# Cross attention on one core: probabilities turned by VectorE and moved by on-chip transfers, in place of TensorE transposes

## The chip, the core and the metric

The kernel runs on one core of a Trainium2 chip. The metric is the device time of one execution in microseconds. Three timed executions of the kernel before took 3097.6, 3097.79 and 3099.24 us (median 3097.79).

## The reference, cut to what matters

The program is one layer of a perceiver: cross attention, a self attention whose weights are normalised over rows and columns 20 times, and a top-1 mixture of eight experts, each behind a layer norm and added to x. Only the first part is touched.

```python
# x (8, 128, 512); ctx (8, 2048, 512); 16 heads of 64
q = einsum('btd,dhk->bthk', layernorm(x), Wq) + bq
k = einsum('bsd,dhk->bshk', ctx, Wk) + bk
v = einsum('bsd,dhk->bshk', ctx, Wv) + bv
scores = einsum('bshk,bthk->bhts', k, q / 8)
probs = softmax(scores, axis=-1)            # per batch and head: 128 tokens x 2048 keys
attn = einsum('bhts,bshk->bthk', probs, v)
x = x + einsum('bthk,hkd->btd', attn, Wo) + bo
```

All is float32. The kernel splits operands into a rounded high part (type fp32r) and the rest, the low part, and multiplies high by high, high by low and low by high.

## The kernel before, in words

The program has stages: `prepare` (queries, split weights), `cross_attention`, `self_attention`, `experts`. The change lies in `cross_attention` (L59 to L591), where five engines each run an instruction list of their own, written out by hand and tied together by semaphores.

The work is a loop over 8 batches, 4 groups of 4 heads, and 4 slots `j` per head. In each slot TensorE (PE) does three things. `weigh(b, h, j-1)` multiplies a quarter (512 keys) of the probabilities of the running head with the values (L374, four matmuls into `o_ps`). `transpose(b, h, j)` turns the next quarter, four 128x128 blocks, keys onto partitions (L361, PSUM tile `probsT_ps`). `fill` makes a sixteenth of the keys and values of the next group (24 or 12 matmuls, L308 for values, L316 for keys): heads 0 and 1 of a group carry value fills, heads 2 and 3 key fills. In slot 1 `score(b, h+1)` makes the scores of the next head (L346, L350). `fill` waits until the fill two slots earlier has left its PSUM bank.

ScalarE (ACT) copies each turned quarter from PSUM as its high part (L467), copies the output sum at slot 0 (L455), makes the exponentials of the next head in four chunks of 512 keys (L448), two in slot 2 and two in slot 3, and takes the high part of each fill (L434, L439). VectorE (DVE) subtracts to get the low part of the turned quarter (L560), adds the two halves of the output (L541), sums rows (L546, L550), takes the maxima of the scores in slot 1 (L535), and the low part of each fill (L520, L527). `weigh` waits for the low part of its quarter (`pt_lo`), and for slot 0 also for the copy of the last head's output, since there is one output bank.

The context of the next batch is loaded from DRAM by SyncE (SP) in pieces of 128 bytes into two staging buffers (L177, 8 pairs of tiles of four DMAs), turned in 32x32 blocks by VectorE (L513), rounded by ScalarE (L428), and its low part made by GpSimd (POOL, L271), one pair per slot in slots 45 to 53 of the 64 slots of a batch. GpSimd does nothing else in the loop.

SP's list holds, per head, the store of the output halves (`o_store`, L237), the load of q (L159), and after three of four heads the weights of a later group (L164, L169). All its DMAs go to one queue. In the last group of the last batch there are no fills; the same four heads run alone, and SP loads what the next stage needs (`early_loads`, L214 to L233).

Of the kernel before, what the change touches and what calls it, by code (L numbers as in the profile page):

```python
# [58 lines left out]
def cross_attention(nc, ctx, wk_split, wv_split, q_split, bk, ident, o_parts, row_scale, shared, key_space, first, early, xo, x_bv, aw, used,  # L59
# [10 lines left out]
    NS, NW = 2, ST // 2  # L70
# [23 lines left out]
    with es:  # L94
# [3 lines left out]
        stage = sb("ctx_stage", [P, NS, DT, 8, 32], F32)  # L98
# [9 lines left out]
        probsT = sb("probsT", [P, 2, 4, 2, P], F32R)  # L108
# [9 lines left out]
        pT = ps("probsT_ps", [P, 4, P], F32)  # L118
        pO = ps("o_ps", [P, 512], F32)

        bias_in = sem("bias_in")
        ctx_in = [sem(f"ctx_in{n}") for n in range(NS)]
# [11 lines left out]
        transposed = sem("transposed")  # L134
# [17 lines left out]
        def turned_bank(alone, j):  # L152


            return pJ[:, 0, :].rearrange("p (k t) -> p k t", k=4) if alone and j % 2 else pT[:, :, :]
# [17 lines left out]

        def ctx_load(sp, b, w):
            rows = ctx[b, 2 * P * w:2 * P * w + 2 * P, :].rearrange("(c i) (t g j) -> g i t c j", i=32, g=4, j=32)
            for g in range(4):
                sp.dma_start(stage[32 * g:32 * g + 32, w % NS, :, :, :], rows[g]).then_inc(ctx_in[w % NS], 16)  # L177

        @block.sync
        def _(sp):  # L180
            def batch(b, last):
                if not last:
                    for w in range(NS):
                        ctx_load(sp, b + 1, w)
                for g in range(XG):
                    more = not (last and g == XG - 1)
                    for i in range(4):
                        h = 4 * g + i
                        if last and g == XG - 1:
                            early_loads(b, i)  # L190
                        for j in range(4):
                            for w in () if last else ctx_pairs(16 * g + 4 * i + j):
                                if w + NS < NW:
                                    sp.wait_ge(ctx_turned, NW * b + w + 1)
                                    ctx_load(sp, b + 1, w + NS)
                            if j == 1 and h > 0:
                                o_store(b, h - 1)
                            if j == 1 and more:

                                sp.wait_ge(scored, 16 * b + h + 1)  # L200
                                q_load(sp, b + 1 if g == 3 else b, (g + 1) % XG, i)
                        if i and not (last and g >= 2):
# [11 lines left out]
            def early_loads(b, i):  # L214
                if i == 0:
# [4 lines left out]
                    for n in range(2):  # L220
                        early.u_load(sp, o_parts, n)
                    sp.dma_start(early.xo[:, :, :], xo.rearrange("(a u) k d -> (u k) a d", u=2)).then_inc(early.xo_in, 16)
                    sp.wait_ge(scale_out, 16 * batches)
                    with nc.allow_non_contiguous_dma(reason="one number per token and head; the bias, once"):
                        sp.dma_start(early.rs[:, 0:B - 1, :], row_scale[0:B - 1].rearrange("b t h -> t b h")).then_inc(early.rs_in, 16)
                        sp.dma_start(early.xbv[:, :], x_bv.rearrange("(a u) k -> (u k) a", u=2)).then_inc(early.xo_in, 16)
                    for n in range(3):
                        sp.dma_start(early.w[:, n, :, :], aw[n].rearrange("(t p) d -> p t d", p=P)).then_inc(early.w_in, 16)
                if i >= 2:
# [27 lines left out]
            wk_load(sp, 1, 1)  # L257
            for b in range(batches - 1):
                batch(b, False)
# [5 lines left out]
        @block.gpsimd  # L265
        def _(pool):
            for b in range(batches - 1):
                for w in range(NW):

                    pool.wait_ge(ctx_hi_done, NW * b + w + 1)  # L270
                    nc.gpsimd.tensor_tensor(ctx_lo[:, :, pair_cols(w)], ctx_raw[:, :, pair_cols(w)],  # L271
                                            ctx_hi[:, :, pair_cols(w)].bitcast(F32), ALU.subtract).then_inc(ctx_lo_done, 1)
            for b in range(2):
                early.add(nc, pool, b)

        @block.tensor
        def _(pe):
# [76 lines left out]
            def transpose(b, h, j, alone):  # L354
                pe.wait_ge(exped, 64 * b + 4 * h + j + 1)
                if alone and 4 * h + j > 16 * (XG - 1):
                    pe.wait_ge(pt_lo, 64 * b + 4 * h + j - 1)
                elif h or j:
                    pe.wait_ge(pt_lo, 64 * b + 4 * h + j)
                for k in range(4):  # L360
                    last = nc.tensor.transpose(turned_bank(alone, j)[:, k, :], probs[:, P * (4 * j + k):P * (4 * j + k) + P], ident[:, :])  # L361
                last.then_inc(transposed, 1)

            def weigh(b, h, j):
# [3 lines left out]
                if j == 0:  # L368
                    pe.wait_ge(o_copied, 16 * b + h + 1)

                    pe.wait_ge(fill_lo, PER * b + (24 if g == 0 else PRO + 16 * g - 8))
                for k in range(4):
                    s = 4 * j + k
                    last = nc.tensor.matmul(pO[:, 0:2 * P], values[:, g % 2, s, i, :],  # L374
                                            probsT[:, j % 2, k, :, :].rearrange("p n t -> p (n t)"),
# [5 lines left out]
            def batch(b, last):  # L381
                for g in range(XG):
# [3 lines left out]
                    for i in range(4):  # L386
                        h = 4 * g + i
                        for j in range(4):
                            m = 16 * g + 4 * i + j
                            if not more:  # L390
                                transpose(b, h, j, True)
# [4 lines left out]
                            if more:  # L396
                                transpose(b, h, j, False)
                            if j == (1 if more else 0) and (more or i < 3):
                                score(b, h + 1)
# [19 lines left out]
        def _(act):  # L419
# [23 lines left out]
            def exp(b, h, c):  # L443

                act.wait_ge(maxed, 16 * b + h + 1)
                if h:
                    act.wait_ge(transposed, 64 * b + 4 * (h - 1) + c + 1)
# [4 lines left out]
            def copy_o(b, h):  # L452
                act.wait_ge(weighed, 64 * b + 4 * h + 4)
                act.wait_ge(o_added, 16 * b + h + 1)
                nc.scalar.copy(o_copy[:, :], pO[:, 0:2 * P]).then_inc(o_copied, 1)  # L455

            def batch(b, last):
                for g in range(XG):
                    more = not (last and g == XG - 1)
                    for i in range(4):  # L460
                        h = 4 * g + i
                        for j in range(4):
                            m = 16 * g + 4 * i + j
                            act.wait_ge(transposed, 64 * b + 4 * h + j + 1)
                            if h or j > 1:
                                act.wait_ge(weighed, 64 * b + 4 * h + j - 1)
                            nc.scalar.copy(probsT[:, j % 2, :, 0, :], turned_bank(not more, j)).then_inc(pt_hi, 1)  # L467
                            if j == 0 and h:
                                copy_o(b, h - 1)
                            if more or i < 3:  # L470
                                for c in ((), (), (0, 1), (2, 3))[j] if more else ((), (0, 1), (2,), (3,))[j]:
# [31 lines left out]
        def _(dve):  # L503
# [6 lines left out]
            def turn_ctx(b, w):  # L510
                dve.wait_ge(ctx_in[w % NS], 64 * (NW // NS * b + w // NS + 1))
                dve.wait_ge(filled, ctx_free(b, w))
                nc.vector.transpose(ctx_raw[:, :, pair_cols(w)], stage[:, w % NS, :, :, :].rearrange("p t c j -> p t (c j)")  # L513
                                    ).then_inc(ctx_turned, 1)
# [37 lines left out]
            def batch(b, last):  # L552
                for g in range(XG):
                    more = not (last and g == XG - 1)
                    for i in range(4):
                        h = 4 * g + i
                        for j in range(4):
                            m = 16 * g + 4 * i + j
                            dve.wait_ge(pt_hi, 64 * b + 4 * h + j + 1)
                            nc.vector.tensor_tensor(probsT[:, j % 2, :, 1, :], turned_bank(not more, j),  # L560
                                                    probsT[:, j % 2, :, 0, :].bitcast(F32),
                                                    ALU.subtract).then_inc(pt_lo, 1)
# [4 lines left out]
                            if j == (1 if more else 0) and (more or i < 3):  # L567
                                maxima(b, h + 1)
                            if more:
# [10 lines left out]
            for no, turn, n in FIRST_ORDER:  # L580
# [7 lines left out]
                fill_lo_vk(no, n % 2, 0, n // 4, n % 4)  # L588
            for b in range(batches - 1):
# [1344 lines left out]
def perceiver(nc, x, ctx_1024, xWq, xbq, xWk, xbk, xWv, xbv, xWo, xbo, aWq, abq, aWk, abk, aWv, abv, aWo, abo,  # L1934
# [6 lines left out]
    row_scale = scratch("row_scale", [B, P, XH])  # L1941
    buf = scratch("expert_rows", [E * CAP + TOK, D])
    ybuf = scratch("expert_results", [E * CAP, D])
    used = []
    with nc.sbuf_tensor("ident", [P, P], F32) as ident:
# [9 lines left out]
        cross_attention(nc, ctx_1024, wk_split, wv_split, q_split, xbk, ident, o_parts, row_scale, shared, key_space, first, early, xWo, xbv,  # L1955
# [39 lines left out]
```

## Time and profile before

| | |
|---|---|
| median of three runs | 3097.79 us |
| profiled execution | 3096.98 us, span of its instructions 3095.3 us |
| TensorE matmul busy | 2934.3 us (95%) |
| VectorE, ScalarE, GpSimd busy | 1641.1, 1457.1, 226.8 us |
| DMA | 252.77 MB, mean 82 GB/s |

Times are microseconds unless marked ns. PE is TensorE's matmuls and PEld its weight loads, which run beside them; matmuls overlap each other, so the distance from the start of one group to the start of the next tells more than busy time. A releaser is what ended an engine's wait. "To landing" is the time from the issue of a DMA to its completion.

### The profile page before, as it was taken

To read this page: it belongs to the slowest core of one execution; us is meant where nothing else is said; L and a number is where in the kernel's file an instruction comes from. 1 tells how busy PE (TensorE), PEld (TensorE's weight loads), DVE (VectorE), ACT (ScalarE), POOL (GpSimd) and SP (SyncE) were. 2 spreads that over 40 slices of the span, in tenths; PEclk is the share of its full clock that TensorE was granted. 3 is DMA by queue.
4 is the path that set the end of the run, shared out by engine and by line. 5 is a ranking of instruction groups with operands and counts; after the bars stand their busy time and mean duration, and the time that the engine had idled before them with its cause. 6 is when DMAs were issued, how large, how long until landed. Compare 5 with 4: busy or idle time off the path is not lost. (4 is left out here: it accounts for less than half of the span.)

```text
span 3095.3 us, 55859 instructions
## 1 busy us (share of the span) xinstructions
PE 2934.3 (95%) x22926; PEld 2558.7 (83%) x22926; DVE 1641.1 (53%) x2582; ACT 1457.1 (47%) x2998; POOL 226.8 (7%) x128
## 2 busy tenths in 40 slices
PE   6899999999999999999999999999979969989997
PEld 5888888888888888888888888888854759879996
DVE  6455655665565656556555655665543475530001
ACT  3455655565565556555555655655541261111110
POOL 0000200020020002002000200100014020110001
PEclk9999999999999999999999999999989955689998
DMA  8411421142142114214211421321163010328651
GB/s 339 118 40 40 89 58 47 38 87 54 41 79 68 38 45 82 61 38 82 52 54 43 83 52 48 68 52 41 38 161 58 1 52 0 110 87 315 243 200 63
DMA packets 451989, 252.77 MB, mean 82 GB/s; under 512 B 253485, under 2 KB 401101, under 8 KB 451268
## 3 DMA queue, kind: packets, MB, share of 16 engines
q1 hardware_dynamic: 449924, 237.27, 28.6%
q10 hardware_dynamic: 576, 8.39, 0.6%
q0 software_dynamic: 1280, 4.20, 0.4%
q8 instruction: 147, 2.41, 0.3%
q14 instruction: 62, 0.51, 0.1%
HBM read 215.09 MB, written 34.70 MB: 81 GB/s over the span
## 5 line engine op out<-in xcount | busy, mean ns | idle before, releaser
L308 PE MATMUL fills<-wv_group,ctxT_hi 128*128 128x256 f32 x4096 | 777.8, 285 | 4.0 <-DMA wv_group<-wv_split 4.0
L316 PE MATMUL fills<-ctxT_hi,wk_pairs 128*128 128x512 f32 x2048 | 703.6, 405 | 0.8 <-DVE keys L527 0.8
L308 PEld LDWEIGHTS fills<-wv_group,ctxT_hi 128*128 128x128 f32 x4096 | 645.1, 189 | 27.0 <-issue 22.3
L527 DVE SCALAR_TENSOR_TENSOR keys<-fills,bk,keys 64x512 fp32r<-64x512 f32 x512 | 383.9, 750 | 389.2 <-ACT keys L439 385.5
L308 PE MATMUL fills<-wv_group,ctxT_lo 128*128 128x256 f32 x2048 | 572.4, 280 | 0.0
L439 ACT ACTIVATE keys<-fills,bk 64x512 fp32r<-64x512 f32 x512 | 349.9, 683 | 402.5 <-PE fills L316 399.2
L316 PEld LDWEIGHTS fills<-ctxT_hi,wk_pairs 128*128 128x128 f32 x2048 | 385.3, 188 | 101.2 <-issue 23.9
L316 PE MATMUL fills<-ctxT_lo,wk_pairs 128*128 128x512 f32 x1024 | 401.2, 392 | 0.0
L374 PE MATMUL o_ps<-probsT,values 128*128 128x256 f32 x2048 | 346.3, 292 | 48.1 <-DVE probsT L560 42.2
L308 PEld LDWEIGHTS fills<-wv_group,ctxT_lo 128*128 128x128 f32 x2048 | 386.9, 189 | 0.0
L374 PEld LDWEIGHTS o_ps<-probsT,values 128*128 128x128 f32 x2048 | 285.7, 191 | 117.6 <-DVE probsT L560 109.8
L560 DVE TENSOR_TENSOR probsT<-probsT_ps,probsT 128x512 fp32r<-128x512 f32 x504 | 347.0, 688 | 67.1 <-ACT probsT L467 59.2
L520 DVE TENSOR_TENSOR values<-fills,values 128x512 fp32r<-128x512 f32 x256 | 176.5, 690 | 368.4 <-ACT values L434 368.1
L434 ACT CAST values<-fills 128x512 fp32r<-128x512 f32 x256 | 150.3, 587 | 456.1 <-PE fills L308 456.1
L448 ACT ACTIVATE probs<-scores,neg_max 128x512 f32<-128x512 f32 x512 | 348.8, 690 | 12.4 <-DVE neg_max L535 10.0
L467 ACT CAST probsT<-probsT_ps 128x512 fp32r<-128x512 f32 x504 | 295.7, 587 | 99.2 <-PE probsT_ps L361 93.3
L361 PE MATMUL probsT_ps<-ident,probs 128*128 128x128 f32 x2016 | 303.2, 273 | 3.8 <-DVE keys L527 3.0
L535 DVE TENSOR_REDUCE neg_max<-scores 128x1 f32<-128x2048 f32 x128 | 292.3, 2284 | 15.3 <-PE scores L350 15.2
L271 POOL TENSOR_TENSOR ctxT_lo<-ctxT_raw,ctxT_hi 128x1024 fp32r<-128x1024 f32 x56 | 134.3, 2399 | 1889.6 <-ACT ctxT_hi L428 1889.6
L361 PEld LDWEIGHTS probsT_ps<-ident,probs 128*128 128x128 f32 x2016 | 233.5, 141 | 4.7 <-DVE keys L527 3.4
L316 PEld LDWEIGHTS fills<-ctxT_lo,wk_pairs 128*128 128x128 f32 x1024 | 193.5, 189 | 33.2
L1876 ACT ACTIVATE f_h<-f_ph,e_b1T 128x161 f32<-128x161 f32 x128 | 50.6, 395 | 224.0 <-PE f_ph L1836 223.9
(212 smaller groups left out, 2874.9 us busy)
## 6 DMA issues: line engine op xcount, KB each, us to landing
e_w<-in_L_ffn_W SPq DMA_DIRECT2D x64, 1024.0 KB, 9.4
wv_group<-wv_split SPq DMA_DIRECT2D x64, 512.0 KB, 4.8
wk_pairs<-wk_split SPq DMA_DIRECT2D x128, 256.0 KB, 3.3
ctx_stage<-in_ctx SPq DMA_DIRECT2D x224, 128.0 KB, 4.0
q<-q_split SPq DMA_DIRECT2D x256, 64.0 KB, 2.7
q_split<-p_qb SPq DMA_DIRECT2D x16, 512.0 KB, 6.7
o_parts<-o_half SPq DMA_DIRECT2D x128, 64.0 KB, 2.6
a_ua<-o_parts SPq DMA_DIRECT2D x32, 256.0 KB, 5.5
```

Of the source, the lines that this page charges most:

```text
L308: last = nc.tensor.matmul(pJ[:, bank[0], 256 * k:256 * k + 256], c[:, t, s:s + P], wv[:, w, t, :], start=t + n == 0, stop=t == DT - 1 and ...
L316: last = nc.tensor.matmul(pJ[:, bank[0], :], wk[:, p, w, t, :], c[:, t, 512 * j:512 * j + 512], start=t + n == 0, stop=t == DT - 1 and n == 2)
L361: last = nc.tensor.transpose(turned_bank(alone, j)[:, k, :], probs[:, P * (4 * j + k):P * (4 * j + k) + P], ident[:, :])
L374: last = nc.tensor.matmul(pO[:, 0:2 * P], values[:, g % 2, s, i, :], probsT[:, j % 2, k, :, :].rearrange("p n t -> p (n t)"), start=s == 0 ...
L434: nc.scalar.copy(values[:, g % 2, n:n + 2, :, 0:DK], pJ[:, bk_, :].rearrange("p (s h k) -> p s h k", s=2, h=4)).then_inc(fill_hi, 1)
L439: last = nc.scalar.activation(keys[hi_rows(j), x, 512 * j:512 * j + 512], pJ[DK * a:DK * a + DK, bk_, :], ACT.Identity, bias=bk_sb[hi_rows ...
L448: nc.scalar.activation(probs[:, 512 * c:512 * c + 512], pS[:, 512 * c:512 * c + 512], ACT.Exp, bias=neg_max[:, h % 2:h % 2 + 1], accum_out ...
L467: nc.scalar.copy(probsT[:, j % 2, :, 0, :], turned_bank(not more, j)).then_inc(pt_hi, 1)
L520: nc.vector.tensor_tensor(values[:, g % 2, n:n + 2, :, DK:2 * DK], pJ[:, bk_, :].rearrange("p (s h k) -> p s h k", s=2, h=4), values[:, g ...
L527: last = nc.vector.scalar_tensor_tensor(out=keys[lo_rows(j), x, 512 * j:512 * j + 512], in0=pJ[DK * a:DK * a + DK, bk_, :], scalar=bk_sb[h ...
L535: nc.vector.tensor_reduce(neg_max[:, h % 2:h % 2 + 1], pS[:, :], AX.X, ALU.max, negate=True).then_inc(maxed, 1)
L560: nc.vector.tensor_tensor(probsT[:, j % 2, :, 1, :], turned_bank(not more, j), probsT[:, j % 2, :, 0, :].bitcast(F32), ALU.subtract).then_ ...
```

## The change

Per head, VectorE turns the probabilities in two halves of 1024 keys with a 32x32 block transpose (`turn_probs`). It reads every fourth number, so that after it each partition holds, for four partitions of the target, 256 numbers each in a row. SP waits for that and issues four DMAs, SBUF to SBUF, of 32 source partitions to 128 target partitions (`probs_move`). ScalarE rounds the quarter from there into a high part in SBUF, GpSimd subtracts to get the low part in place. The four TensorE transposes per slot, their PSUM bank and VectorE's subtraction go. TensorE does `score` before `weigh` in slot 1, the output sum has two PSUM banks, and the exponentials sit one slot earlier. The context of the next batch is first copied DRAM to DRAM into the order that the turn needs (`ctx_move`, 32 DMAs over heads 0 to 10) and then loaded in eight DMAs of 512 KB from slot 45 on and turned in place. In the last group, the loads for the next stage are spread over the slots.

```diff
+        turned = sb("probs_turned", [P, 4, 8, 32], F32)
+        probsT = sb("probsT", [P, 3, 4, 8, 32], F32R)
+        pO = ps("o_ps", [P, 2, 512], F32)
+        def raw_half(n): return 1 + n % 2
+        def quarter(part, j): return probsT[:, part, :, 4 * (j % 2):4 * (j % 2) + 4, :]
+        def ctx_move(sp, b, n):
+            w, g = n // 4, n % 4
+            rows = ctx[b, 2 * P * w:2 * P * w + 2 * P, :].rearrange("(c i) (t g j) -> g i t c j", i=32, g=4, j=32)
+            sp.dma_start(ctx_runs[b - 1, w, 32 * g:32 * g + 32, :, :, :], rows[g]).then_inc(ctx_moved, 16)
+        def ctx_load(sp, b, w):
+            sp.wait_ge(filled, ctx_free(b - 1, w))
+            sp.dma_start(ctx_raw[:, :, pair_cols(w)], ctx_runs[b - 1, w].rearrange("p t c j -> p t (c j)")).then_inc(ctx_in[w], 16)
+        def probs_move(sp, n):
+            sp.wait_ge(probs_turned, n + 1)
+            if n >= 2:
+                sp.wait_ge(weighed, 2 * n - 2)
+            for g in range(4):
+                sp.dma_start(probsT[:, raw_half(n), g, :, :].bitcast(F32), turned[32 * g:32 * g + 32, :, :, :]).then_inc(probs_in[n % 2], 16)
 SP, per slot j of head h:
+   slots 45 to 48:  ctx_load of two pairs (after ctx_moved)
+   j == 0:  probs_move(32 * b + 2 * h + 1); move_ctx(h, 0); move_ctx(h, 1)
    j == 1:  o_store(b, h - 1); q_load
+   j == 2:  probs_move(32 * b + 2 * h + 2); move_ctx(h, 2)
    after the head:  wv_load or wk_load, once the head's last fill is done
 TensorE:
-   transpose(b, h, j): four 128x128 transposes per slot
+   slot 1: score(b, h + 1), then weigh(b, h, 0), then fill
+   weigh: o_copied of one head earlier; raw = raw_half(2 * h + j // 2), probsT[:, 0:raw + 1:raw, :, 4 * (j % 2) + k, :]
 ScalarE, per slot:
-   act.wait_ge(transposed, ...); copy(probsT[:, j % 2, :, 0, :], turned_bank(not more, j))
+   act.wait_ge(probs_in[n % 2], 64 * (n // 2 + 1)); copy(quarter(0, j), quarter(raw_half(n), j))
-   exponentials: ((), (), (0, 1), (2, 3))[j]
+   exponentials: ((), (0,), (1, 2), (3,))[j]
 GpSimd, per slot:
+   pool.wait_ge(pt_hi, ...); tensor_tensor(quarter(raw_half(n), j), quarter(raw_half(n), j), quarter(0, j), ALU.subtract)
+   then the low part of one context pair, in its slots
 VectorE:
-   tensor_tensor(probsT[:, j % 2, :, 1, :], turned_bank, probsT[:, j % 2, :, 0, :], ALU.subtract)   per slot
+   def turn_probs(b, h, f):   # slot 2: f = 0, slot 3: f = 1, of the next head, ahead of the fill's low part
+       n = 32 * b + 2 * h + f
+       dve.wait_ge(exped, 2 * n + 2)
+       if n:
+           dve.wait_ge(probs_in[(n - 1) % 2], 64 * ((n - 1) // 2 + 1))
+       nc.vector.transpose(turned[:, :, :, :], probs[:, 1024 * f:1024 * f + 1024].rearrange("p (c j a) -> p a c j", c=8, j=32, a=4)
+                           ).then_inc(probs_turned, 1)
```

## Rows read from the trace of the kernel before

**Rows 1.** Stretches: us, busy us (instructions) by engine, clock, DMA share, GB/s.
```profile
695.00:969.00 274.00, 268.98 (x1789) 233.84 (x1790) 165.27 (x232) 156.07 (x312) 19.17 (x8) 1.00 0.26 58
2270.00:2310.00 40.00, 26.45 (x150) 20.67 (x149) 21.23 (x32) 18.52 (x45) 4.74 (x2) 0.84 0.97 230
```
**Rows 2.** Timeline, TensorE, one slot with scores: start, length, what.
```profile
1003.01 0.64 PE L374 MATMUL o_ps<-probsT,values 128*128 128x256 f32 x4
1003.49 0.60 PE L361 MATMUL probsT_ps<-ident,probs 128*128 128x128 f32 x4
1003.84 1.17 PE L346 MATMUL scores<-keys,q 128*128 128x512 f32 x4
...
1005.61 0.51 PE L316 MATMUL fills<-ctxT_hi,wk_pairs 128*128 128x512 f32 x1
...
1008.49 0.64 PE L374 MATMUL o_ps<-probsT,values 128*128 128x256 f32 x4
```
**Rows 3.** Timeline, TensorE, the scores of three heads running.
```profile
712.81 1.18 PE L346 MATMUL scores<-keys,q 128*128 128x512 f32 x4
729.42 1.17 PE L346 MATMUL scores<-keys,q 128*128 128x512 f32 x4
746.61 1.17 PE L346 MATMUL scores<-keys,q 128*128 128x512 f32 x4
```
**Rows 4.** Timeline, SyncE, the store that ends a batch, twice.
```profile
420.73 0.43 SPq L212 DMA_DIRECT2D row_scale<-scale  x1
694.99 0.43 SPq L212 DMA_DIRECT2D row_scale<-scale  x1
```
**Rows 5.** Groups by line, whole span: count, busy, mean ns, idle before, releaser.
```profile
L527 DVE SCALAR_TENSOR_TENSOR keys<-fills,bk,keys 64x512 fp32r<-64x512 f32 x512 | 383.9, 750 | 389.2 <-ACT keys L439 385.5
L439 ACT ACTIVATE keys<-fills,bk 64x512 fp32r<-64x512 f32 x512 | 349.9, 683 | 402.5 <-PE fills L316 399.2
L448 ACT ACTIVATE probs<-scores,neg_max 128x512 f32<-128x512 f32 x512 | 348.8, 690 | 12.4 <-DVE neg_max L535 10.0
L467 ACT CAST probsT<-probsT_ps 128x512 fp32r<-128x512 f32 x504 | 295.7, 587 | 99.2 <-PE probsT_ps L361 93.3
L535 DVE TENSOR_REDUCE neg_max<-scores 128x1 f32<-128x2048 f32 x128 | 292.3, 2284 | 15.3 <-PE scores L350 15.2
L520 DVE TENSOR_TENSOR values<-fills,values 128x512 fp32r<-128x512 f32 x256 | 176.5, 690 | 368.4 <-ACT values L434 368.1
L271 POOL TENSOR_TENSOR ctxT_lo<-ctxT_raw,ctxT_hi 128x1024 fp32r<-128x1024 f32 x56 | 134.3, 2399 | 1889.6 <-ACT ctxT_hi L428 1889.6
L513 DVE STREAM_TRANSPOSE ctxT_raw<-ctx_stage 128x1024 f32<-128x1024 f32 x56 | 69.7, 1244 | 38.9 <-DMA ctx_stage<-in_ctx 38.3
L428 ACT CAST ctxT_hi<-ctxT_raw 128x1024 fp32r<-128x1024 f32 x56 | 58.7, 1049 | 0.2
L541 DVE TENSOR_TENSOR o_half<-o_copy 128x128 f32<-128x128 f32 x128 | 37.9, 296 | 6.6 <-DMA o_parts<-o_half 5.2 <-ACT o_copy L455 1.2
L1387 DVE TENSOR_TENSOR s_c<-s_c 128x32 f32<-128x32 f32 x76 | 15.5, 204 | 2.6
L996 POOL TENSOR_TENSOR x<-x,a_xbo 128x512 f32<-128x512 f32 x8 | 10.1, 1268 | 1.7 <-DVE a_xbo L1020 1.7
L1387 DVE TENSOR_TENSOR s_c<-s_c 128x64 f32<-128x64 f32 x2 | 0.5, 249 | 0.1
```
**Rows 6.** SyncE's output stores, 700 to 880 us: issue ns min/median/max, and landing.
```profile
L237 SPq DMA_DIRECT2D o_parts<-o_half x10: 325/325/326, 711.0 to 862.7; - x10
...
DMA to landing us min/median/max: 1.5/1.5/4.0
```
**Rows 7.** The same of the context loads.
```profile
L177 SPq DMA_DIRECT2D ctx_stage<-in_ctx x3: 677/916/940, 699.7 to 701.3; - x3
...
DMA to landing us min/median/max: 4.3/4.4/4.6
```
**Rows 8.** SyncE's loads of q, 700 to 880 us.
```profile
L159 SPq DMA_DIRECT2D q<-q_split x22: 444/592/929, 702.3 to 863.6; - x22
```

More of the change, by code:

```diff
@@ L150, in lo_rows, with raw_half, quarter @@
             return hi_rows(j + 1)
-        def turned_bank(alone, j):
-            return pJ[:, 0, :].rearrange("p (k t) -> p k t", k=4) if alone and j % 2 else pT[:, :, :]
+        def raw_half(n):
+            return 1 + n % 2
+        def quarter(part, j):
+            return probsT[:, part, :, 4 * (j % 2):4 * (j % 2) + 4, :]
         def q_load(sp, b, g, i):
@@ L181, in batch, with move_ctx @@
             def batch(b, last):
-                if not last:
-                    for w in range(NS):
-                        ctx_load(sp, b + 1, w)
+                def move_ctx(h, k):
+                    n = 3 * h + k
+                    if not last and n < 4 * NW:
+                        ctx_move(sp, b + 1, n)
                 for g in range(XG):
@@ L212, in batch, with early_scales, early_loads @@
                     sp.dma_start(row_scale[b, :, :], scale[:, :]).then_inc(scale_out, 16)
-            def early_loads(b, i):
-                if i == 0:
+            def early_scales(b):
+                sp.wait_ge(scale_out, 16 * batches)
+                with nc.allow_non_contiguous_dma(reason="one number per token and head; the bias, once"):
+                    sp.dma_start(early.rs[:, 0:B - 1, :], row_scale[0:B - 1].rearrange("b t h -> t b h")).then_inc(early.rs_in, 16)
+                    sp.dma_start(early.xbv[:, :], x_bv.rearrange("(a u) k -> (u k) a", u=2)).then_inc(early.xo_in, 16)
+            def early_loads(b, i, j):
+                if (i, j) == (0, 1):
                     sp.wait_ge(filled, PRO + PER * b + 16 * XG - 16)
@@ L219, in early_loads @@
                         sp.wait_ge(o_out[n], 128 * 2 + 16)
-                    for n in range(2):
-                        early.u_load(sp, o_parts, n)
+                    early.u_load(sp, o_parts, 0)
+                if (i, j) == (0, 2):
+                    early.u_load(sp, o_parts, 1)
+                if (i, j) == (1, 1):
                     sp.dma_start(early.xo[:, :, :], xo.rearrange("(a u) k d -> (u k) a d", u=2)).then_inc(early.xo_in, 16)
[L223 to L226, printed above, removed]
+                if (i, j) == (1, 2):
                     for n in range(3):
                         sp.dma_start(early.w[:, n, :, :], aw[n].rearrange("(t p) d -> p t d", p=P)).then_inc(early.w_in, 16)
-                if i >= 2:
+                if i >= 2 and j == 3:
                     sp.wait_ge(early.added, i - 1)
@@ L266, in _, with probs_lo, lo_ctx @@
         def _(pool):
[L267 to L274, printed above, removed]
+            def probs_lo(b, h, j):
+                n = 2 * h + j // 2
+                pool.wait_ge(pt_hi, 64 * b + 4 * h + j + 1)
+                nc.gpsimd.tensor_tensor(quarter(raw_half(n), j), quarter(raw_half(n), j).bitcast(F32), quarter(0, j).bitcast(F32),
+                                        ALU.subtract).then_inc(pt_lo, 1)
+            def lo_ctx(b, w):
+                pool.wait_ge(ctx_hi_done, NW * b + w + 1)
+                nc.gpsimd.tensor_tensor(ctx_lo[:, :, pair_cols(w)], ctx_raw[:, :, pair_cols(w)],
+                                        ctx_hi[:, :, pair_cols(w)].bitcast(F32), ALU.subtract).then_inc(ctx_lo_done, 1)
+            for b in range(batches):
+                for h in range(XH):
+                    for j in range(4):
+                        probs_lo(b, h, j)
+                        for w in () if b == batches - 1 else ctx_pairs(4 * h + j, 1):
+                            lo_ctx(b, w)
+                    if b == batches - 1 and h in (XH - 3, XH - 2):
+                        early.add(nc, pool, h - (XH - 3))
         @block.tensor
@@ L352, in score @@
                 last.then_inc(scored, 1)
[L354 to L362, printed above, removed]
             def weigh(b, h, j):
@@ L389, in batch @@
                             m = 16 * g + 4 * i + j
-                            if not more:
-                                transpose(b, h, j, True)
+                            if j == (1 if more else 0) and (more or i < 3):
+                                score(b, h + 1)
                             if j:
@@ L558, in batch @@
                             m = 16 * g + 4 * i + j
[L559 to L562, printed above, removed]
+                            if b == 0 and m == 0:
+                                turn_probs(0, 0, 1)
                             if j == 0 and h:
```

74 lines of the change are left out of this document (41 added, 33 removed).

## The prediction

> **What bounds the kernel now.** I read busy time by stretch first. In the 274 us of one batch of cross attention TensorE is busy for 269, at full clock, while VectorE is busy for 165, ScalarE for 156 and GpSimd for 19, and the DMA engines for 0.26 of the time [rows 1]. So this stage, eight such batches or some 70% of the span, is set by the length of TensorE's list, and the reader should see there what a slot costs. In the timeline of one slot, from start to start: weigh 0.48 us, four transposes 0.35, scores 1.77, fill 2.88 [rows 2]. A head is four slots and one set of scores: 4 x (0.48 + 0.35 + 2.88) + 1.77 = 16.6. The scores of successive heads lie 16.6 apart where the head carries value fills and 17.2 where it carries key fills [rows 3]; the 0.6 is TensorE waiting for VectorE's low parts. Mean 16.9. A batch from store to store takes 274.3, or 17.14 per head [rows 4], so the slots in which the next context is made ready cost 0.24 x 16 = 3.8 us per batch on top.
>
> **What the change removes.** The transposes stand on TensorE's path with nothing beside them: 4 x 0.35 = 1.4 us per head. Without them a head is 15.2 us at least. This holds for 124 heads, all but the four of the last group, which have no fills.
>
> **What it adds.** First the way of one half of the probabilities. It is turned by VectorE, at a time t, and brought to its partitions in a time D, from the end of the turn to the last landing.
>
> For t, the turn of the context has the same operation and size and takes 1.24 (L513, [rows 5]), but reads its numbers side by side. The new one reads every fourth float. The only row with a step is L1387, which reads and writes every third float: 45 ns more for 32 more numbers, 1.41 ns each, where side by side it is (2284 - 690) / 1536 = 1.04 (L535 and L520, [rows 5]). I scale the excess of 0.37 by 4/3, as the step is a third longer: 1.53 ns, 1024 numbers and 0.18 fixed (1.24 less 1024 x 1.04) give t = 1.75, an estimate between that row and the next value. The lower end is 1.24, the upper end two steps per number, 1.24 + 1024 x 1.04 ns = 2.3.
>
> For D no row shows a transfer from SBUF to SBUF. Four DMAs are issued one after another; an issue on SyncE takes between 0.33 (output store) and 0.59 (load of q) [rows 6, 8]. A small store from SBUF lands 1.5 after its issue [rows 6]; this one is twice as large, for which I add 0.2. With 0.59, as q's rows are 1 KB long like these: 3 x 0.59 + 1.5 + 0.2 = 3.5. Lower end 3 x 0.33 + 1.7 = 2.7; upper end the landing of the context loads, 4.4 [rows 7], behind three issues: 5.4.
>
> The buffer `turned` is single. VectorE's turn of the second half waits until the first half has landed, and behind that wait stand the low part of the fill, the output's sum, the next maxima and the next turn. That makes a ring from one first turn to the next: D, the second turn, low part of the fill of slot 3, output and row sums, low part of the fill of slot 0, maxima, first exponential chunk, high part of the fill of slot 1, then either its low part (key fills) or the rounding of a quarter and the second chunk (value fills), and the turn. Durations from [rows 5]: key low part 1.50 (two of 0.750), key high part 1.37 (two of 0.683), value low part 0.69, value high part, like any 128x512 copy of ScalarE, 0.59, maxima 2.28, chunk 0.69, output sum 0.30, and for the two tiny row sums 0.20 each. Without D and t:
> value head after value head 6.9; key after value 0.69 + 0.70 + 1.50 + 2.28 + 0.69 + 1.37 + 1.50 = 8.7; key after key 9.5; value after key 7.7.
> With D + 2t = 3.5 + 3.5 = 7.0 the ring takes 13.9, 15.7, 16.5 and 14.7. TensorE's own 15.2 is longer in the first and last. Mean over a group: (15.2 + 15.7 + 16.5 + 15.2) / 4 = 15.65. Saved: (16.9 - 15.65) x 124 = 155 us.
>
> GpSimd's low part of a quarter: the nearest row, 128x512 floats, is 1.27 (L996, [rows 5]); four per head fill a third of it. In key heads the way from fill to the weigh after next is 1.37 + 0.59 + 1.27 = 3.23 against 3.36 (a weigh and a fill), so about 0.2 late with the hand-overs, which the ring covers in my sum; if it is gone, a key head costs 15.4. The low part taken off VectorE (four of 0.69) is replaced by two turns: no relief. The second output bank and the new order of score and weigh cost nothing: TensorE does the same work in between, and no wait is added.
>
> SyncE: per head eight moves at 0.59, three context moves like L177 at 0.92, store 0.33, q 1.18 and weights about 1.2, 10.4 of 15.65 us. A move that waits holds back the store, q and the weights, all needed a head or more later. ScalarE's new wait for a half holds back its copy of the output and the high part of a fill; in the ring the half lands before that fill is done. Traffic: 32 halves of 0.52 MB, 4.2 MB written and 4.2 loaded is 25 MB more per batch; at 58 / 0.26 = 223 GB/s [rows 1] that is 113 us, so a share of about 0.7 of 250. Room, but with queueing.
>
> The context slots: a slot with a context pair puts 0.59 (high part of the fill), 1.05 (L428), then 2.40 and 1.27 on GpSimd in line before the weigh, 5.3 against 3.36 in slots without scores; six such slots, and what is late in one is made up in the next, so 3 x 2 = 6, and 2 for moves behind the 512 KB loads: 8 per batch instead of 3.8, 4 x 7 = 28 lost. If GpSimd ran beside it, nothing.
>
> The last group: the queues are full there already, 0.97 at 230 GB/s [rows 1]. Seven halves of 0.52 MB more take 16 us. The first head waits once for a move, t and D less what stands beside them: 3.
>
> Sum: -155 + 28 + 16 + 3 = -108. The profiled execution took 3097.0 (span 3095.3 and 1.7 around it), 0.8 under the median: 2989, so **2990** against the median.
>
> **Rivals.** *The turn is slow.* If the step of four floats costs two reads' time, t = 2.3 and D + 2t = 8.1: 15.2, 16.8, 17.6, 15.8, mean 16.35, saved 0.55 x 124 = 68 less 47: **3077**. For it: the strided row is already slower than side by side; against it: that row is short, two instances of one size. The Trainium skill, page "SBUF — State Buffer", section "Door 1: The DMA port swizzle", says that SBUF is read in lines of 16 bytes, that two hits per line are needed for full rate and that an access which crosses to a new line is penalised; four floats are one line, so by that rule every read crosses, and this rival's time is what a halved rate would give. No row here shows a 16-byte step. Chance 0.25.
>
> *The transfers come late*, the slower side. One mechanism: the four DMAs of a half stand in the one queue behind weights, context moves and each other, and VectorE waits for them in the ring with all its work behind. At D = 5.4, t = 1.75: 15.8, 17.6, 18.4, 16.6, mean 17.1, 0.2 x 124 = 25 lost, 47 as above, and 7 x 1.9 = 13 in the last group: **3182**. It decides from D = 4.8, where the mean is 16.5 and the gain of 47 just pays the rest. For it: context loads land in 4.4 [rows 7]. Against it: moves are issued one to two slots after the weights, and the queues are idle for most of a head now [rows 1]. Chance 0.22.
>
> *TensorE stays the only bound.* t = 1.24, D = 2.7: the longest ring is 14.7, heads take 15.2 and 15.4, 1.6 x 124 = 198 less 47: **2946**. For it: L513's row. Chance 0.15.
>
> **How the numbers follow.** Forecast 0.38, slow turn 0.25, late 0.22, only TensorE 0.15. The range goes from 2925 (the last rival with a context stretch as dear as before, 28 less, is 2918) to 3190 (the late rival at its price); what is left out are both surprises together. No change is within 0.2%, 6 us, about what a measurement of this kernel can tell. The slow turn's margin is only 20 us, so of its 0.25 I count 0.15 as faster, 0.05 as the same and 0.05 as slower. Faster: 0.38 + 0.15 + 0.15 = 0.68; the same 0.05; slower 0.22 + 0.05 = 0.27.
>
> **What would show it.** Transposes of probabilities gone from TensorE; the turn's mean at 1.24, 1.75 or 2.3; its landing, from the four issues, at 2.7 to 3.5 or over 4.8; scores 15.2 apart in value heads and about 16 in key heads; VectorE waiting for the DMA in key heads. Wrong would be: scores 17 apart, TensorE waiting for GpSimd or ScalarE for most of the loss, or a last group well over 56 us (40 now, [rows 1]).

## The result and the profile after

The changed kernel takes 3282.15 us (median of four; before 3097.69 on the same chip): ratio 1.0597, interval 1.0581 to 1.0613. It is 6% slower; 2990 was forecast, and the range ended at 3190. The profiled execution has a span of 3283.7 us.

The whole loss lies in cross attention. Its last batch ended at 2310 us before and at 2499 after, and the stages behind keep their lengths. From store to store the six middle batches take 294.3 us on average, against 274.3 [rows 4]; the forecast was 258.4 (16 x 15.65 + 8).

The page of the changed kernel: TensorE's busy time, the costliest groups that the change touches (busy, mean ns, then idle time before and what ended it), and the moves:

```profile
PE 2828.2 (86%) x20878; PEld 2413.6 (74%) x20878; DVE 1831.3 (56%) x2326; ACT 1439.3 (44%) x2998; POOL 881.7 (27%) x640
...
L307 POOL TENSOR_TENSOR probsT<-probsT 128x512 fp32r<-128x512 f32 x512 | 657.5, 1287 | 1610.1 <-ACT probsT L504 1608.1
L557 DVE STREAM_TRANSPOSE probs_turned<-probs 128x1024 f32<-128x1024 f32 x256 | 523.4, 2044 | 535.4 <-DMA probsT<-probs_turned 491.9
...
L414 PE MATMUL o_ps<-probsT,values 128*128 128x256 f32 x2048 | 377.5, 309 | 231.4 <-POOL probsT L307 230.7
...
L395 PE MATMUL scores<-keys,q 128*128 128x512 f32 x512 | 161.0, 442 | 92.4 <-issue 86.0
...
probsT<-probs_turned SPq DMA_DIRECT2D x1024, 128.0 KB, 2.7
```

TensorE lost its transposes, yet its share fell from 95% to 86%: it waits 231 us for GpSimd's low part and 92 before scores. GpSimd is the engine that came last there, and for the scores the page names none ("issue"); neither is yet the cause. The row that matters is L557: a turn takes 2.04 us, and VectorE stands 492 us before turns until the moves land.

One batch, and the last group, from its last fill to its last weigh, by stretch (columns as in [rows 1]; the third line is the last group of the kernel before):

```profile
744.00:1033.00 289.00, 254.02 (x1539) 214.73 (x1539) 189.31 (x200) 153.77 (x312) 101.02 (x72) 0.96 0.54 128
...
2428.90:2497.90 69.00, 28.21 (x92) 19.89 (x92) 27.31 (x24) 19.79 (x47) 24.71 (x18) 0.58 0.80 200
...
2265.70:2309.30 43.60, 27.76 (x156) 21.98 (x156) 22.47 (x33) 19.91 (x46) 4.74 (x2) 0.84 0.96 225
```

Against [rows 1] TensorE is busy for 254 of 289, not 269 of 274, at a mean clock of 0.96. The last group takes 69.0 us instead of 43.6, 25 more; 19 more (16 + 3) were forecast.

The timeline of VectorE in a key head of the changed kernel shows the ring itself:

```profile
854.45 2.03 DVE L557 STREAM_TRANSPOSE probs_turned<-probs 128x1024 f32<-128x1024 f32 x1
856.50 1.51 DVE L571 SCALAR_TENSOR_TENSOR keys<-fills,bk,keys 64x512 fp32r<-64x512 f32 x2
861.17 2.03 DVE L557 STREAM_TRANSPOSE probs_turned<-probs 128x1024 f32<-128x1024 f32 x1 [3.16 <-DMA probsT<-probs_turned]
863.24 1.52 DVE L571 SCALAR_TENSOR_TENSOR keys<-fills,bk,keys 64x512 fp32r<-64x512 f32 x2
864.79 0.29 DVE L585 TENSOR_TENSOR o_half<-o_copy 128x128 f32<-128x128 f32 x1
...
865.38 1.51 DVE L571 SCALAR_TENSOR_TENSOR keys<-fills,bk,keys 64x512 fp32r<-64x512 f32 x2
866.92 2.29 DVE L579 TENSOR_REDUCE neg_max<-scores 128x1 f32<-128x2048 f32 x1
...
873.10 2.03 DVE L557 STREAM_TRANSPOSE probs_turned<-probs 128x1024 f32<-128x1024 f32 x1
```

The first turn ends at 856.48, the second starts at 861.17: D is 4.69 here. Over the 129 turns that wait so its median is 4.75 and its mean 5.01. SyncE issues four moves in 2.52 us, and the last lands 2.7 after its own issue:

```profile
856.50 2.52 SPq L195 DMA_DIRECT2D probsT<-probs_turned  x4
```

The scores of one group in TensorE's timeline:

```profile
795.02 2.04 PE L395 MATMUL scores<-keys,q 128*128 128x512 f32 x4 [3.18 <-issue]
811.80 1.08 PE L395 MATMUL scores<-keys,q 128*128 128x512 f32 x4
828.38 1.08 PE L395 MATMUL scores<-keys,q 128*128 128x512 f32 x4
844.13 1.08 PE L395 MATMUL scores<-keys,q 128*128 128x512 f32 x4
864.86 1.16 PE L395 MATMUL scores<-keys,q 128*128 128x512 f32 x4 [1.60 <-issue]
```

Four heads take 69.8 us, 17.5 each; the second and third group of a batch take 70.6 on average over the six middle batches. The ring of the prediction with the measured sizes, D + 2t = 4.75 + 4.08 = 8.83, gives 15.7 + 17.5 + 18.3 + 16.5 = 68.0, and with the mean of D, which is what adds up over many heads, 9.1 and 16.0 + 17.8 + 18.6 + 16.8 = 69.2. So the formula holds to 2%, and its two inputs were too small. The 20.7 us before 864.86 is where the ring comes out on TensorE: the scores of a new group need the low part that VectorE made at 863.24, behind the second turn.

### The profile page after: what moved, and what is told of

It reads as the page before. It is cut to its first block and busy times, and to the rows that moved or that the text cites. A ratio compares the mean times of both kernels' runs of the same rounds, so it can differ in the third digit from the quotient of the medians.

```text
span 3283.7 us, 53056 instructions
## 1 busy us (share of the span) xinstructions
PE 2828.2 (86%) x20878; PEld 2413.6 (74%) x20878; DVE 1831.3 (56%) x2326; ACT 1439.3 (44%) x2998; POOL 881.7 (27%) x640
## 5 line engine op out<-in xcount | busy, mean ns | idle before, releaser
L307 POOL TENSOR_TENSOR probsT<-probsT 128x512 fp32r<-128x512 f32 x512 | 657.5, 1287 | 1610.1 <-ACT probsT L504 1608.1
L557 DVE STREAM_TRANSPOSE probs_turned<-probs 128x1024 f32<-128x1024 f32 x256 | 523.4, 2044 | 535.4 <-DMA probsT<-probs_turned 491.9
L357 PEld LDWEIGHTS fills<-wv_group,ctxT_hi 128*128 128x128 f32 x4096 | 663.8, 195 | 33.1 <-DVE keys L571 25.9
L414 PE MATMUL o_ps<-probsT,values 128*128 128x256 f32 x2048 | 377.5, 309 | 231.4 <-POOL probsT L307 230.7
L414 PEld LDWEIGHTS o_ps<-probsT,values 128*128 128x128 f32 x2048 | 297.1, 198 | 349.3 <-POOL probsT L307 318.9
L571 DVE SCALAR_TENSOR_TENSOR keys<-fills,bk,keys 64x512 fp32r<-64x512 f32 x512 | 384.0, 750 | 200.1 <-ACT keys L475 190.7
L365 PEld LDWEIGHTS fills<-ctxT_hi,wk_pairs 128*128 128x128 f32 x2048 | 400.1, 195 | 85.5 <-issue 1.1
L504 ACT CAST probsT<-probsT 128x512 fp32r<-128x512 f32 x512 | 317.9, 622 | 207.3 <-DMA probsT<-probs_turned 205.6
L357 PEld LDWEIGHTS fills<-wv_group,ctxT_lo 128*128 128x128 f32 x2048 | 400.3, 195 | 0.0
L579 DVE TENSOR_REDUCE neg_max<-scores 128x1 f32<-128x2048 f32 x128 | 292.3, 2283 | 18.8 <-PE scores L399 17.3
L395 PE MATMUL scores<-keys,q 128*128 128x512 f32 x512 | 161.0, 442 | 92.4 <-issue 86.0
L564 DVE TENSOR_TENSOR values<-fills,values 128x512 fp32r<-128x512 f32 x256 | 171.9, 672 | 108.6 <-ACT values L470 107.7
L395 PEld LDWEIGHTS scores<-keys,q 128*128 128x128 f32 x512 | 100.1, 211 | 120.8 <-issue 98.4
```

Source lines behind the costliest of these rows:

```text
L307: nc.gpsimd.tensor_tensor(quarter(raw_half(n), j), quarter(raw_half(n), j).bitcast(F32), quarter(0, j).bitcast(F32), ALU.subtract).then_in ...
L357: last = nc.tensor.matmul(pJ[:, bank[0], 256 * k:256 * k + 256], c[:, t, s:s + P], wv[:, w, t, :], start=t + n == 0, stop=t == DT - 1 and ...
L365: last = nc.tensor.matmul(pJ[:, bank[0], :], wk[:, p, w, t, :], c[:, t, 512 * j:512 * j + 512], start=t + n == 0, stop=t == DT - 1 and n == 2)
L395: nc.tensor.matmul(pS[:, 512 * c:512 * c + 512], q[:, i, 0, :], keys[:, i, 512 * c:512 * c + 512], start=True, stop=False)
L414: last = nc.tensor.matmul(pO[:, h % 2, 0:2 * P], values[:, g % 2, s, i, :], probsT[:, 0:raw + 1:raw, :, 4 * (j % 2) + k, :], start=s == 0, ...
L504: nc.scalar.copy(quarter(0, j), quarter(raw_half(n), j).bitcast(F32)).then_inc(pt_hi, 1)
```

## The experiments

Theory: the ring (first turn, landing, second turn, VectorE's other work, first turn of the next head) sets the head, with t and D too large. Rivals: GpSimd's low part, contention with the context copies, TensorE's list and its clock. All ratios are to the kernel before.

**The turn reads side by side.** The exponential does the reordering instead.

```diff
-nc.scalar.activation(probs[:, 512 * c:512 * c + 512], pS[:, 512 * c:512 * c + 512], ACT.Exp, ...
+nc.scalar.activation(probs[:, 1024 * (c // 2):1024 * (c // 2) + 1024].rearrange("p (a c j) -> p a c j", a=4, c=8, j=32)[:, :, 4 * (c % 2):4 * (c % 2) + 4, :],
+                     pS[:, 512 * c:512 * c + 512].rearrange("p (c j a) -> p a c j", c=4, j=32, a=4), ACT.Exp, ...
-nc.vector.transpose(turned, probs[half f].rearrange("p (c j a) -> p a c j", ...))
+nc.vector.transpose(turned, probs[half f].rearrange("p (a c j) -> p a c j", ...))
```

> Changed: the exponential reads the scores with a step and writes the probabilities in the order in which the turn wants them, so that VectorE's turn reads its numbers side by side; everything else is the changed kernel. Ring theory (turn, four moves, wait of VectorE on the single buffer, second turn, VectorE's other work set a head): the turn falls from 2.04 to about 1.24 us, as L513 had it before, D + 2t from 8.7 to 7.1, so a head loses about 1.2 of its 1.6 where the ring binds, 124 x 1.2 = 150: 3130, between 3100 and 3180. Rival, the low part on GpSimd between rounding and weigh is the bound: its chain does not contain the turn, less than 50 us: 3235 to 3282. Rival, the clock alone: idles stay as long, nothing: 3282.

3101.98 us, ratio 1.0013 (1.0 to 1.0025): 180 less. The turn takes 1.24 as expected, and D stays as it was, at 4.76:

```profile
L558 DVE STREAM_TRANSPOSE probs_turned<-probs 128x1024 f32<-128x1024 f32 x256 | 318.5, 1244 | 489.1 <-DMA probsT<-probs_turned 445.6
```

1.6 us less of 2t per head gave 180 us: 113 us of time for each us of D + 2t. The GpSimd rival's 50 is out. But t and D are not the whole loss: with this run's sizes (t 1.24, mean D 5.07) the prediction's own sum gives 3027, and 75 us are left.

**Turned in place.** No second buffer, so VectorE doesn't wait for the landing; ScalarE does, a head later. The edit comes on top of the one above.

```diff
-dve.wait_ge(probs_in[(n - 1) % 2], 64 * ((n - 1) // 2 + 1))
-nc.vector.transpose(turned, ...)
+nc.vector.transpose(probs[:, 1024 * f:1024 * f + 1024], probs[:, 1024 * f:1024 * f + 1024])
 probs_move(sp, n):
-sp.dma_start(probsT[...], turned[32 * g:32 * g + 32, ...])
+sp.dma_start(probsT[...], probs[32 * g:32 * g + 32, 1024 * (n % 2):1024 * (n % 2) + 1024] ...)
 exp(b, h, c):
-act.wait_ge(probs_turned, 32 * b + 2 * (h - 1) + c // 2 + 1)
+act.wait_ge(probs_in[c // 2], 64 * (16 * b + h))
```

> Changed: as in the run with the side-by-side turn, and the turn works in place, with no second buffer. VectorE no longer waits for the landing of the first half before it turns the second; ScalarE's exponential of the next head waits for the landing instead, which is a head later. Ring theory: with D out of VectorE's ring the heads are TensorE's again, 15.2 to 15.6 us, 124 x (17.4 - 15.5) = 235 less: 3045, between 3000 and 3100; the stretch of the context and the last group keep their loss. GpSimd rival: the wait of TensorE for the low part stays, 3200 or more.

3018.32 us, ratio 0.9743 (0.9727 to 0.9759): 84 less again, faster than the kernel before. The turn no longer waits for a landing, and TensorE's wait before scores is 3 us where it was 92:

```profile
L555 DVE STREAM_TRANSPOSE probs<-probs 128x1024 f32<-128x1024 f32 x256 | 318.1, 1243 | 82.3 <-ACT probs L483 78.9
...
L394 PE MATMUL scores<-keys,q 128*128 128x512 f32 x512 | 141.5, 399 | 3.0 <-DVE keys L569 3.0
```

With both edits the ring is gone, and so are 264 us.

**Fewer issues in D.**

```diff
-for g in range(4): sp.dma_start(probsT[:, raw_half(n), g, :, :], turned[32 * g:32 * g + 32, :, :, :])
+for g in range(2): sp.dma_start(probsT[:, raw_half(n), 2 * g:2 * g + 2, :, :], turned[64 * g:64 * g + 64, :, :, :])
...   (the two waits for a half count 32 in place of 64)
```

> Changed: the changed kernel, and a half is brought over by two DMAs of 64 source partitions, not four of 32; the same bytes, but the numbers come to other places, so the weighing is of another order of keys. Theory (D is mostly the issue of four DMAs one after another, 2.52 of 4.65 us): two issues save 1.2 us of D in every turn's wait, 124 x 0.9 = 110 less, 3170, between 3130 and 3220. Rival (the bytes set D, 256 KB land that much later): 3260 to 3290.

3216.53 us, ratio 1.0371 (1.0353 to 1.039): 66 less where the theory expected 110, near the upper end of its range. Two issues went, but a move of 256 KB lands after 3.6 us where one of 128 KB takes 2.7; D's median is 4.41 (mean 4.56 for 5.01). Both the issues and the bytes are in D.

**No context copies.**

```diff
-if not last and n < 4 * NW: ctx_move(sp, b + 1, n)
+if b == 0 and n < 4 * NW: ctx_move(sp, b + 1, n)
...   (ctx_load reads ctx_runs[0, w] in every batch)
```

> Changed: the copies that order the next batch's context in DRAM run for the first context only, and every later batch loads that one; this leaves out the ordering of six contexts. Rival, the copies hold up the moves (one queue, 32 DMAs per batch): D falls from 4.6 to the 3.5 of the forecast in heads 0 to 10, 0.7 a head x 66 and more: 100 us less, 3180. Ring theory: D is the four issues of SyncE (4 x 0.63) and the way of the last DMA, both there without the copies; 0 to 40 us less: 3240 to 3282.

3279.3 us, ratio 1.0565 (1.0535 to 1.0595): no gain, D 4.76. The copies don't hold up the moves.

**GpSimd's part made small**, in the changed kernel:

```diff
-nc.gpsimd.tensor_tensor(quarter(raw_half(n), j), ...)
+nc.gpsimd.tensor_tensor(quarter(raw_half(n), j)[:, 0, 0, :], ...)
```

> Changed: GpSimd makes the low part of 32 of the 512 numbers of a quarter only; this leaves out most of the low part of the probabilities. GpSimd rival (TensorE waits for L307, 319 us by the weight loads and 231 by the matmuls): its 1.29 us falls to about 0.2, the wait goes, 150 us or more less: 3130 or below. Ring theory: GpSimd is only the last link of a chain that is late as a whole; the ring of VectorE keeps its length, 30 to 60 us less from heads where the weigh is first: 3220 to 3250.

3267.05 us, ratio 1.0542 (1.0524 to 1.0559): 15 less, outside both ranges and even under the ring's 30. TensorE's longest wait in the page was hardly a cause.

**Work put back on TensorE**, ahead of the weigh's wait, in the changed kernel:

```diff
+pe.wait_ge(fill_lo, PRO + PER * b + m - 1)
+for k in range(4): nc.tensor.transpose(pJ[:, m % 2, P * k:P * k + P], ident[:, :], ident[:, :])
```

> Changed: the changed kernel with four 128x128 transposes of a constant per slot put back on TensorE, ahead of the weigh's wait, 0.35 us each slot as the kernel before had; their output is overwritten. Ring theory (VectorE's ring of about 17.3 us a head sets the pace, TensorE's 15.2 + 1.4 = 16.6 still fits): -40 to +50: 3240 to 3330; if the idle of TensorE is what lowers its clock, the granted clock rises over 0.915 and the time comes out at the lower end. Rival, TensorE's list is in series with the loss: 124 x 1.4 = 174 more: 3450.

3304.48 us, ratio 1.0673 (1.0655 to 1.0691): 22 more. Of 174 us of work 152 vanish in TensorE's idle time; its list was not the bound. The mean clock rose from 0.915 to 0.931, and the time did not fall.

**Exponentials in the old order**, alone:

```diff
-for c in ((), (0,), (1, 2), (3,))[j]
+for c in ((), (), (0, 1), (2, 3))[j]
```

> Changed: the changed kernel with the exponentials in the order of the kernel before (two chunks in slot 2, two in slot 3), and nothing else. Ring theory: from the maxima to the first turn there were first chunk, high and low part of slot 1's fill (0.69 + 1.37 + 1.50 in key heads, 0.69 + 0.59 + 0.62 + 0.69 in value heads); now there are two chunks (1.56): 2.0 and about 1.0 shorter, and half of it is left where another link takes over: 124 x 0.75 = 95 less: 3190, between 3120 and 3250. Rival: the exponentials a slot later make all behind them late, 3300 or more.

3262.71 us, ratio 1.0535 (1.0517 to 1.0552): 20 less where 95 was expected, outside the range that I gave. VectorE's waits before turns show why the shorter chain is no gain here:

```profile
DVE probs_turned L557 <- DMA probsT<-probs_turned: 488.0, 130, 8.3
...
DVE probs_turned L557 <- ACT probs L484: 142.9, 118, 3.4
```

The wait for the landing is as long as before (491.9), and 100 us of waiting for the exponentials have come in beside it (142.9, where the changed kernel has 41.8).

**The low part ahead of the turn**, in the changed kernel:

```diff
+fill_lo_vk(...)
 turn_probs(b, h + 1, ...)
-fill_lo_vk(...)
```

> Changed: the changed kernel, and VectorE makes the low part of a slot's fill ahead of that slot's turn, not behind it. Theory of the missed dependency: the scores of a group's first head need the keys' low parts of slot 3 two heads on, and these stand behind the second turn and its wait for the landing; TensorE waits there 31 times, 92 us in all, and runs at half clock afterwards. Ahead of the turn they are done in time: 90 to 130 us less, 3150 to 3190. Theory of the ring alone (D and two turns set the pace, the low part is one more link in either place): 0 to 30 less, 3250 to 3285.

3442.6 us, ratio 1.1115 (1.1095 to 1.1135): both theories missed, 160 slower. TensorE's waits before scores went as expected, from 92 us to 3, and came back doubled before the weigh:

```profile
PE o_ps L414 <- POOL probsT L307: 462.6, 240, 9.6
...
L395 PE MATMUL scores<-keys,q 128*128 128x512 f32 x512 | 142.8, 402 | 3.0 <-DVE keys L571 3.0
```

Now a turn waits for the fill of its own slot. VectorE's waits ahead of the fills' low parts grow from 298 us (107.7 and 190.7 in the changed kernel) to 647, so that the moves start later:

```profile
DVE values L564 <- ACT values L470: 344.9, 193, 6.2
DVE keys L571 <- ACT keys L475: 301.7, 159, 4.0
```

So this run alone does not tell whether the scores' wait was a cause of its own. The in-place run speaks against it: its edits touch only the ring, and that wait went with it.

**In place, and exponentials in the old order** (the three diffs of the side-by-side turn, the turn in place and the old order together):

> Changed: as the in-place turn, and ScalarE makes the exponentials in the order of the kernel before (two chunks in slot 2, two in slot 3) and not one slot earlier. Theory: in key heads of the in-place run the first chunk waits for the maxima and holds back the high part of slot 1's fill (836.48, though the fill ends at about 835.2), and so the rounding, GpSimd's low part and the weigh of slot 2, for which TensorE waits 1.33 us (839.90). With the chunk behind, this wait falls to about 0.1: key heads 16.4 to 15.2, 62 x 1.2 = 75 less: 2943, between 2920 and 2970. Rival: the later exponentials make the turns and so the landings late, the wait moves to the first weigh of a head: 3000 to 3050.

2938.92 us, ratio 0.9489 (0.9473 to 0.9505), 79 less than in place alone. In the in-place run ScalarE's timeline of a key head has the cause, a chunk that waits for the maxima ahead of a high part whose fill is done:

```profile
835.67 0.69 ACT L483 ACTIVATE probs<-scores,neg_max 128x512 f32<-128x512 f32 x1 [3.39 <-DVE neg_max L577]
...
836.48 1.38 ACT L474 ACTIVATE keys<-fills,bk 64x512 fp32r<-64x512 f32 x2
837.88 0.62 ACT L504 CAST probsT<-probsT 128x512 fp32r<-128x512 f32 x1
```

GpSimd then starts at 838.57 and the weigh at 839.90, after 1.33 us of waiting. The same edit was worth 20 us under the ring and 79 without it.

**The same extra work in that kernel** (the diff of the work put back on TensorE on top):

> Changed: the in-place kernel with late exponentials, and the same four constant transposes per slot ahead of the weigh's wait as in the run with extra work; their output is overwritten. If TensorE's list sets the pace there, as the forecast had it, 124 x 1.4 = 174 more, less what falls into the waits for GpSimd that are left (about 110): 3020 to 3110. Rival, another engine still sets it, as in the changed kernel where the same work cost 22: 2940 to 2980.

3091.88 us, ratio 0.9976 (0.9966 to 0.9986): 153 of the 174 more. TensorE's list is the bound again, and its scores lie 16.6 apart as in [rows 3]:

```profile
829.23 1.09 PE L394 MATMUL scores<-keys,q 128*128 128x512 f32 x4
...
845.79 1.08 PE L394 MATMUL scores<-keys,q 128*128 128x512 f32 x4
```

**Context rounded ahead of the fill**, on top of the exponentials' old order:

```diff
+for w in ctx_pairs(m, 1): hi_ctx(b, w)
 fill_hi_vk(...)
-for w in ctx_pairs(m, 1): hi_ctx(b, w)
```

> Changed: as the run with the late exponentials, and ScalarE's rounding of a context pair stands ahead of the high part of the same slot's fill, not behind it. Theory: in the context slots two causes add up, ScalarE's 1.05 us between the fill's high part and the next quarter's rounding, and GpSimd's 2.4 us before its 1.29; the first goes, as ScalarE waits 2 to 3 us for the fill there, the second starts earlier; 8 slots x 0.7 x 7 batches = 40 less than the run without it: 2905. Rival, GpSimd alone sets these slots (3.7 us against TensorE's 3.2): 10 or less.

2918.09 us, ratio 0.9419 (0.9403 to 0.9434), the fastest full version: 21 less, half of what was expected. A batch takes 247.7 on average, and in one TensorE is busy nearly throughout:

```profile
650.00:897.00 247.00, 241.72 (x1541) 207.38 (x1539) 174.32 (x202) 155.21 (x314) 101.92 (x73) 0.99 0.62 150
```

**Small GpSimd part, there** (the diff of GpSimd's small part on top):

> Changed: the run with late exponentials and early context, and GpSimd makes the low part of 32 of a quarter's 512 numbers only; this leaves out most of the low part of the probabilities. Theory: with VectorE's ring gone, what TensorE still waits for is GpSimd (91 us, most in the context slots, where 1.29 + 2.4 exceed TensorE's 3.2): 40 to 90 less, 2830 to 2880, where the same edit in the changed kernel gave 15. Rival, those waits belong to ScalarE's rounding ahead of it: 20 or less.

2876.51 us, ratio 0.9281 (0.9265 to 0.9298): 42 less, against 15 in the changed kernel. TensorE's wait for GpSimd goes from 90.8 to 66.5 us, which is 24 of the 42; where the other 18 come from was not followed.

## Why the prediction was wrong, step by step

- **Transposes removed.** Right: they were priced at 1.4 us a head, 174 in all, and putting the same work back where TensorE is the bound costs 153. That this is close to the forecast's net gain of 155, which had the ring in it, is chance.
- **The turn, t = 1.75.** Too small: 2.04, inside its bounds. The row that it was scaled from (a step of three, 32 numbers) understated a step of four: (2.04 - 0.18) / 1024 is 1.82 ns per number, 1.75 times the 1.04 side by side. The Trainium skill, page "SBUF — State Buffer", section "Door 1: The DMA port swizzle", says that an access which crosses to a new 16-byte line pays. The trace agrees with the direction (2.04 us for 1.24). The page gives no size; the halving was my own reading, and its t of 2.3 is too much.
- **D = 3.5.** Too small by 1.25 (by 1.5 in the mean), and the step that failed most, as 2t is too small by only 0.6: the issues were nearly right (0.63 each for 0.59), but the landing takes 2.7, not the 1.7 taken from a small store to DRAM. The middle of its bounds, 4.05, would have been nearer.
- **The ring.** Right as a mechanism. D + 2t is 8.83 instead of 7.0, and 9.1 with the mean D. By the prediction's own formula a head then takes 17.3 us, not 15.65: 124 x 1.65 = 205 of the 292 us by which the time was missed. So the state that the rival of late transfers needed (8.9) came about, by D and t together, and it was priced 100 us too low. The sum with these sizes is 3195, just past the end of the range; the rest is what the sum left out.
- **The rest, some 87 us**, lies in terms that the sum had at nothing or too low. From scores to scores, the four groups of a middle batch take 73.3, 70.8, 70.3 and 80.1 us on average, where the ring with the measured sizes gives 69.2.

  The 1.4 us in the second and third group sit in the last key head and go with TensorE's clock. The ring was added up with the scores and fills at full clock, and the clock falls after TensorE's idle time. Two stretches of the changed kernel (columns as above; 0.57 is the mean clock of a stretch partly at 1.2, partly at 2.4 GHz):

```profile
852.50:856.00 3.50, 1.24 (x8) 1.00 (x8) 3.05 (x3) 3.44 (x8) 1.27 (x1) 1.00 0.07 19
856.00:860.00 4.00, 4.00 (x13) 3.14 (x12) 1.97 (x3) 1.54 (x4) 1.28 (x1) 0.57 0.47 102
```

  TensorE was idle for 2.26 us of the first, and the fill behind it took 4.34 us instead of 2.88 [rows 2]. Where the scores of a new group fall into such a stretch (2.04 us at 795.02 above, after 3.18 idle), VectorE's maxima wait for them, in the ring:

```profile
784.59 2.04 DVE L557 STREAM_TRANSPOSE probs_turned<-probs 128x1024 f32<-128x1024 f32 x1
...
798.26 2.29 DVE L579 TENSOR_REDUCE neg_max<-scores 128x1 f32<-128x2048 f32 x1 [0.89 <-PE scores L399]
803.18 1.52 DVE L571 SCALAR_TENSOR_TENSOR keys<-fills,bk,keys 64x512 fp32r<-64x512 f32 x2 [2.62 <-ACT keys L475]
804.72 2.04 DVE L557 STREAM_TRANSPOSE probs_turned<-probs 128x1024 f32<-128x1024 f32 x1
```

  From first turn to first turn this key head takes 20.1 us; the one shown further up, with its scores at full clock (1.16 us), takes 18.65. Of the sixteen heads at this place (the last of the first and second group in eight batches) the six with the scores at full clock take 18.7 to 19.0 us, the ten with them wholly or partly at half clock 20.05 to 22.3; the formula has 18.6. In the pair shown, 0.9 of the 1.5 us more is the maxima's wait. The same 20878 matmuls are busy for 2828 us here and for 2723 in place; how much of these 105 us lies on the ring, in such heads or outside of them, stays open.

  The first group takes 2.7 us more than the next two. There VectorE waits, once per batch, until the scales made of the row sums of the batch before are stored, 2.1 us on average. The ring left this out; from first turn to first turn the head takes 18.8 us, and 16.9 at the same place in the next two groups:

```profile
DVE scale L594 <- DMA row_scale<-scale: 14.6, 7, 3.1
```

  The context slots cost 9.5 us per batch, not 8, and the last group 25 more than before, not 19.
- **GpSimd "about 0.2 late" in key heads.** Wrong: I let the high part start when its fill ends, and left out that the moved exponential stands ahead of it and waits for the maxima. It is worth 79 us, but only once the ring is gone.
- **Contention.** Rightly small: without the copies D is the same.

## What to carry to other kernels

A single buffer between an engine and a DMA makes a ring, and every us in it, turn and landing alike, counts once or twice per head; price it with the upper bounds before counting what the bound engine saves. Where reordering can ride on a pass that has to be made anyway (here the exponential), and the operation can work in place, the ring goes. The same edit was worth 15 or 42, 20 or 79, 22 or 153 us depending on the bound: find the bound before judging an edit, and don't take the engine named in the longest wait for the cause.

## What the hardware showed that was not expected

- ScalarE's exponential reading PSUM with a step of four floats, and writing runs of 128, takes 690 ns, as in [rows 5] side by side; VectorE's turn with the same step took 2.04 instead of 1.24 us.
- VectorE's sum of the output halves, 0.30 us in [rows 5], takes 1.17 on average in place, where it falls beside GpSimd's low part, and 0.29 where that part is small (first row in place, second row the run with the small part):

```profile
L583 DVE TENSOR_TENSOR o_half<-o_copy 128x128 f32<-128x128 f32 x128 | 149.1, 1165 | 92.5 <-ACT o_copy L491 89.9
```

```profile
L583 DVE TENSOR_TENSOR o_half<-o_copy 128x128 f32<-128x128 f32 x128 | 37.5, 293 | 174.5 <-ACT o_copy L491 173.8
```

  The Trainium skill, page "GPSIMD Engine Reference", section "1. Specifications", says that GpSimd shares its way to SBUF with VectorE and that VectorE's instructions with two SBUF inputs contend for it. The rows agree: this sum has two. In the changed kernel the 47 sums that meet no GpSimd work take 0.29 us on average, and the 56 that lie mostly beside it 0.81. The turn, with one input (1.24), and the key low part, which has one of its two in PSUM (750 ns), keep their times beside GpSimd.
